# Reordering the second half of an RWKV group turn on three engines

## What was changed

On TensorE the projection of v stands before `reduce(4)` and not behind it, and the projection of r and `mix(4)` stand before `reduce(5)`. On VectorE the small copy of the state column moves from between product 9 and scan 9 to behind the second norm's centring; the addition that signals `head_out` moves from between product 11 and scan 11 to behind scan 11, and the second norm's scale moves ahead of it and of the fourth mix term. On GpSimd each of `add_token(0)` to `add_token(3)` moves from behind the multiply of items 8 to 11 (the first: from ahead of item 8's waits) to between that item's waits and its multiply; `add_token(4)` moves from behind multiply 12 to item 13. Multiplies 9 to 11 wait for product n + 1 before they start; multiplies 14 and 15 wait for one product less.

```diff
--- before.py
+++ after.py
@@ -681,29 +681,28 @@
 
                 wait(pe, "mix_term", f, 12)
                 mix(3)
+                wait(pe, "mixed", f, 3)
+                wait(pe, "k", f, 1)
+                project_half("v", m.xm[2], 0, 2, "v_sum")
+
             if rec:
                 wait(pe, "head_out", i, 1)
                 reduce(4, i)
             if front:
-                wait(pe, "mixed", f, 3)
-                wait(pe, "k", f, 1)
-                project_half("v", m.xm[2], 0, 2, "v_sum")
-
                 wait(pe, "decay_hidden", f, 1)
                 wait(pe, "mix_term", f, 16)
                 for c in range(C):
                     mm = pe.matmul(chunk(4 + c // 2, c % 2), m.low[0:DD, c * P:(c + 1) * P], m.thl[0:DD, :], start=True,
                                    stop=True)
                 mm.then_inc(sem("decay_sum"), 1)
+                wait(pe, "mixed", f, 4)
+                project_half("r", m.xm[3], 0, 3, "r_sum")
+
+                wait(pe, "decay_rate", f, 4)
+                mix(4)
+
             if rec:
                 reduce(5, i)
-            if front:
-                wait(pe, "mixed", f, 4)
-                project_half("r", m.xm[3], 0, 3, "r_sum")
-
-                wait(pe, "decay_rate", f, 4)
-                mix(4)
-
             if back:
                 wait(pe, "ffn_mix", b, 4)
                 if front:
@@ -875,13 +874,11 @@
                 dve.tensor_tensor(xg(g - 1), psum[:, 2:4, 0:2 * N].rearrange("p a (b n) -> p a b n", b=2), xg(g - 1),
                                   ALU.add).then_inc(sem("x1"), 1)
 
-            product(9)
-            if back:
-                dve.tensor_copy(m.xs2[:, :, :, 0], core.st[:, :, 0, ds(g - 1, NB)]).then_inc(sem("state0_in_xs2"), 1)
-            scan(9)
+            step(9)
             if back:
                 wait(dve, "x1", b, 1)
                 m.n2.dve_center(dve, xg(g - 1), b)
+                dve.tensor_copy(m.xs2[:, :, :, 0], core.st[:, :, 0, ds(g - 1, NB)]).then_inc(sem("state0_in_xs2"), 1)
                 ahead(1, dve, "scale", rec, back)
             if front:
                 if rec:
@@ -896,12 +893,13 @@
                 mix_term(2)
                 rest(1, dve, "scale 3", front, rec)
 
-            product(11)
+            step(11)
+            if back:
+                m.n2.scale(dve, b)
             if rec:
                 wait(dve, "r_states_sum", i, 4)
                 wait(dve, "bonus", i, 1)
                 dve.tensor_tensor(half(m.bon, 0), full(6), half(m.bon, 0), ALU.add).then_inc(sem("head_out"), 1)
-            scan(11)
             if front:
                 if rec:
                     wait(dve, "r_sum", i, 2)
@@ -909,8 +907,6 @@
                 if not rec and after.tail:
                     dve.wait_ge(*after.done)
                     columns()
-            if back:
-                m.n2.scale(dve, b)
 
             step(12)
             if back:
@@ -1148,29 +1144,24 @@
                 pool.tensor_tensor(seq(m.xm[x]), seq(m.xm[x]), m.xs[:, :, :, 1:E], ALU.add).then_inc(sem("mixed"), 1)
 
             for n in range(16):
-                if front and n == 8:
-                    add_token(0)
                 if rec:
                     if n % 8 == 0:
                         wait(pool, "r", i, n // 8 + 1)
                     sv = m.ring[n % 4].rearrange("p (h c) (b e) -> p h (c b) e", h=2, b=NB)[:, :, :, 0:L]
                     rb = pairs(m.r, n // 8).unsqueeze(1).broadcast_to([P, 2, 2 * NB, L])
                     wait(pool, "states", i, n + 1)
+                    if n < 15:
+                        wait(pool, "kv", i, n + 2)
+                    elif front:
+                        wait(pool, "kv", f, 1)
+                if front and 8 <= n < 12:
+                    add_token(n - 8)
+                if front and n == 13:
+                    add_token(4)
+                if rec:
                     if n == 13:
                         wait(pool, "kv", i, 16)
-                    elif n > 13 and front:
-                        wait(pool, "kv", f, n - 13)
-                    elif n < 9 or n == 12:
-                        wait(pool, "kv", i, n + 2)
                     pool.tensor_tensor(sv, sv, rb, ALU.mult).then_inc(sem("r_states"), 1)
-                if front and 9 <= n < 12:
-                    if rec:
-                        wait(pool, "kv", i, n + 2)
-                    add_token(n - 8)
-                if front and n == 12:
-                    if rec:
-                        wait(pool, "kv", i, 15)
-                    add_token(4)
 
         turns(pool, body)
 
```

More of the change, by code:

```diff
@@ L697, in body @@
                 mm.then_inc(sem("decay_sum"), 1)
-            if rec:
-                reduce(5, i)
-            if front:
                 wait(pe, "mixed", f, 4)
@@ L705, in body @@
                 mix(4)
+            if rec:
+                reduce(5, i)
             if back:
```

## The program it belongs to

```python
def _block(x, state, ...):
    xa = _ln(x, ln1_w, ln1_b)
    sx = jnp.concatenate([state[:, 1:2] - xa[:, :1], xa[:, :-1] - xa[:, 1:]], axis=1)
    xxx = jnp.tanh((xa + sx * maa_x) @ maa_w1).reshape(b, l, 5, DM)
    xxx = jnp.einsum('blfd,fde->blfe', xxx, maa_w2)
    xm = xa[:, :, None] + sx[:, :, None] * (maa_stack + xxx)
    xk, xw, xv, xr, xg = (xm[:, :, j] for j in range(5))
    w = jnp.exp(-jnp.exp(time_decay + jnp.tanh(xw @ td_w1) @ td_w2)).reshape(b, l, h, s_)
    r, k, v = (xr @ Wr.T), (xk @ Wk.T), (xv @ Wv.T)        # each split into 32 heads of 16
    g = jax.nn.silu(xg @ Wg.T)
    def step(s, rkvw):
        r_t, k_t, v_t, w_t = rkvw
        a = k_t[..., :, None] * v_t[..., None, :]
        out = jnp.einsum('bhi,bhij->bhj', r_t, u * a + s)
        s = a + w_t[..., :, None] * s
        return (s, out)
    _, out = jax.lax.scan(step, s0, rkvw)
    ...                                                      # norm of each head, og
    x1 = x + og * g @ Wo.T
    xc = _ln(x1, ln2_w, ln2_b)
    sx2 = jnp.concatenate([state[:, 0:1] - xc[:, :1], xc[:, :-1] - xc[:, 1:]], axis=1)
    xk2, xr2 = xc + sx2 * ffn_maa_k, xc + sx2 * ffn_maa_r
    rr = jax.nn.sigmoid(xr2 @ Wfr.T)
    kk = jnp.square(jax.nn.relu(xk2 @ Wfk.T))
    return x1 + rr * (kk @ Wfv.T)
```

## Where the time went without the edit

| | |
|---|---|
| time, median of 3 runs | 2982.11 us (2980.37 to 2984.96) |
| profiled execution: own time, span | 2982.11 us, 2980.3 us |
| TensorE (PE) busy | 2767.7 us, 93% |
| VectorE (DVE) busy | 2020.5 us, 68% |
| ScalarE (ACT) busy | 1333.1 us, 45% |
| GpSimd (POOL) busy | 661.0 us, 22% |
| L741 products | x256, 296.2 us, mean 1157 ns |
| L756 scans | x256, 469.5 us, mean 1834 ns |
| L1165 r multiplies | x256, 446.4 us, mean 1747 ns |
| L1148 token adds | x80, 142.8 us, mean 1785 ns |

### One profiled run, no edit

One profiled execution on the slowest core, in us unless ns is written; L12 is line 12 of the kernel. 1 busy time (PEld: TensorE's weight loads), 2 busy tenths in 40 slices (PEclk: granted clock), 3 DMA queues, 4 the chain that ended last, 5 costly groups with the idle time before them and its releaser, 6 DMA issues.

```text
span 2980.3 us, 53530 instructions
## 1 busy us (share of the span) xinstructions
PE 2767.7 (93%) x18016; PEld 2152.9 (72%) x18016; DVE 2020.5 (68%) x4921; ACT 1333.1 (45%) x3438; POOL 661.0 (22%) x436
## 2 busy tenths in 40 slices
PE   7999999987999999689999999999999889999986
PEld 7555555776888888585554555799999778888866
DVE  2878777579999999654555555511101899999992
ACT  0888888553444443253444444332311244444432
POOL 0010101025444444200000000000000444444440
PEclk9999999988999999899999999999999999999988
DMA  2101010323333333300000000201001433333340
GB/s 110 37 25 36 24 36 13 134 62 100 93 90 88 92 94 95 102 28 20 21 20 20 30 20 10 114 22 66 0 0 48 109 95 96 94 89 89 94 125 12
DMA packets 96168, 182.86 MB, mean 61 GB/s; under 512 B 10250, under 2 KB 87626, under 8 KB 92334
## 3 DMA queue, kind: packets, MB, share of 16 engines
q1 hardware_dynamic: 96046, 181.27, 19.7%
HBM read 171.34 MB, written 9.90 MB: 61 GB/s over the span
## 4 chain that ended last, share of the span: by engine, by line
PE 67%; DVE 12%; issue 10%; ACT 8%; POOL 1%; DMA 1%; DVEq 0%; SPq 0%; ACTq 0%; POOLq 0%
PE psum L530 20%; PE psum L318 10%; PE psum L2014 6%; PE psum L1901 4%; PE psum L1372 3%; DVE psum L741 3%; ACT arena L1657 3%; ACT arena L2266 2%; PE psum L1914 2%; PE psum L521 2%; PE psum L1956 2%; PE psum L537 2%; PE psum L1384 2%; PE psum L544 2%; DVE arena L756 2%
## 5 line engine op out<-in xcount | busy, mean ns | idle before, releaser
L530 PEld LDWEIGHTS psum<-arena 128*128 128x128 f32 x4096 | 710.4, 195 | 136.7 <-issue 75.5
L530 PE MATMUL psum<-arena 128*128 128x200 f32 x4096 | 760.9, 343 | 46.3 <-DVE arena L925 22.5
L1165 POOL TENSOR_TENSOR arena<-arena 128x800 f32<-128x800 f32 x256 | 446.4, 1747 | 473.3 <-DVE psum L741 452.1
L756 DVE TENSOR_TENSOR_SCAN arena<-arena,psum 128x808 f32<-128x808 f32 x256 | 469.5, 1834 | 19.1 <-PE psum L521 5.9
L318 PE MATMUL psum<-arena 128*128 128x200 f32 (+1 forms) x1920 | 333.0, 335 | 15.1 <-POOLq L140 13.4
L318 PEld LDWEIGHTS psum<-arena 128*128 128x128 f32 x1920 | 328.5, 192 | 17.5 <-POOLq L140 13.3
L1657 ACT ACTIVATE arena<-arena 100x361 f32<-100x361 f32 x512 | 300.5, 590 | 86.7 <-DVE arena L1584 85.1
L741 DVE TENSOR_TENSOR psum<-arena 128x808 f32<-128x808 f32 x256 | 296.2, 1157 | 5.5
L1148 POOL TENSOR_TENSOR arena<-arena 128x800 f32<-128x800 f32 x80 | 142.8, 1785 | 707.8 <-DVE arena L764 523.0
L1584 DVE CUSTOM_DVE_ANT_0 arena<-psum,arena 100x361 f32<-100x361 f32 x512 | 253.9, 529 | 45.4 <-ACT arena L1657 37.9
L1372 PEld LDWEIGHTS psum<-arena 100*128 100x128 f32 x1536 | 145.9, 141 | 131.1 <-ACT arena L1669 60.3
(11 more groups left out here) (143 smaller groups left out, 3830.4 us busy)
## 6 DMA issues: line engine op xcount, KB each, us to landing
arena<-v_rows SPq DMA_DIRECT2D x512, 202.0 KB, 3.2
arena<-ctxT SPq DMA_DIRECT2D x32, 722.0 KB, 4.2
arena<-L_w SPq DMA_DIRECT2D x10, 1024.0 KB, 8.0
arena<-L_w SPq DMA_DIRECT2D x8, 1152.0 KB, 16.0
v_rows<-arena SPq DMA_DIRECT2D x32, 202.0 KB, 2.1
arena<-L_fc SPq DMA_DIRECT2D x4, 1024.0 KB, 7.9
arena<-L_pj SPq DMA_DIRECT2D x4, 1024.0 KB, 15.6
arena<-xT SPq DMA_DIRECT2D x4, 800.0 KB, 12.0
```

What stands on the lines that cost most here:

```text
L530: mm = pe.matmul(chunk(bank, j), m.W[n][:, k, c * P:(c + 1) * P], src[:, k, :], start=k == 0, stop=k == C - 1)
L756: dve.tensor_tensor_scan(m.ring[n % 4].rearrange("p j e -> p (j e)"), m.we[:, cc].rearrange("p j e -> p (j e)"), m.kv, 0.0, ALU.mult, ALU. ...
L1165: pool.tensor_tensor(sv, sv, rb, ALU.mult).then_inc(sem("r_states"), 1)
```

## Forecast, written ahead of the run

TensorE and VectorE were taken as both nearly full (75.30 and 72.97 of 76.02 us a turn). 1.5 + 0.8 = 2.3 us a turn, over 12 full and about two worth of partial turns, gave 32 us: 3013 us, 2994 to 3034.

## On the chip

The kernel now needs 0.83% more time.

The changed kernel took 3003.28 us (median; 2997.95 to 3005.59), the kernel before 2980.37 us beside it: ratio 1.0083, 95% interval 1.0069 to 1.0096. It is 22.9 us slower, under one per cent, but the interval lies clear of 1.

The account below looks back on a forecast made before the run.

Parts of the forecast that it names:

- a sum of 32 us: Whole kernel: 1.5 + 0.8 = 2.3 us more a turn, over 12 full turns and about two worth of partial ones.
- its larger term: Each turn: 1.5 us lost, from product 12 and the fourth token add coming 1 to 2 us later.
- this thought for the second reduce: TensorE, projection waiting for the fourth token add: the reduce of 0.8 us that stood before it now stands behind.
- Whether product 12 and the fourth add come 1 to 2 us late: End of a turn's chain: longer scale, plus up to 0.9 us if the copy is blocked, delays both 1 to 2 us.
- as allowed for: VectorE's small copy: up to 0.9 us, should it be blocked too.
- 0.5 forecast: GpSimd's third token add: starts some 0.5 us later.
- The step that failed: VectorE, second norm's scale: runs where the GpSimd multiply of 1.74 us stands, so ends about 1.0 us longer than before.
- both overlaps: Later in a turn, VectorE: the shift subtraction meets a GpSimd multiply (up to 1.7 us), and product 0 does too.
- The partial turns: Turns that are not full: counted as about two full turns' worth, at 2.3 us a turn.
- The strongest way to the other side: Freed products 2 and 9 (1.7 us) outweigh new overlaps, TensorE's 0.7 us waits vanish in 14 turns: about 2972 us; faster 0.09.

## Afterwards

### Why the prediction was right in sign and size, and wrong in two of its steps

The forecast was 3013 us, from a sum of 32 us: 2.3 us more in each of twelve full turns and as much as two more for the partial ones. Measured were 3003.28 us (2980.37 before, ratio 1.0083, interval 1.0069 to 1.0096), 22.9 us more, with 1.5 to 2.4 us more in a full turn. That the sum came so near is in part luck: in a turn at full clock its larger term, 1.5 us for a late fourth token add, measured 0.06 us, and waits that it did not price took the place.

**The main cause.** TensorE is full in a turn (75.3 of 76.0 us), and the token adds of GpSimd hold up its projections as soon as they are late or as soon as nothing stands ahead of them to fill the time. The change did both: before the projection of v TensorE now idled 1.14 us instead of 0.30. VectorE was made late by operations that read only SBUF and were moved to where a GpSimd multiply runs: the small copy went from 0.16 to 0.99 us. With VectorE's order alone put back, the kernel took 2983.4 us (ratio 1.0015, interval 1.0004 to 1.0027), so about 20 of the 23 us hang on it, given the new TensorE and GpSimd lists. Moving only that copy, with the rest of VectorE's order as before, took 3005.3 us (1.008); moving only the scale took 3005.2 us (1.0077), the scale then 2.30 us long instead of 0.98. The parts do not add up: with only the copy put back, the kernel was not faster (3011.4 us, 1.0098, where the interval of 1.0078 to 1.0119 overlaps that of the whole change), since the delayed copy had let the scale start 0.06 us ahead of the multiply and now it started 0.26 us behind one.

**TensorE's order.** Put alone into the kernel before, it cost 0.47% (2994.9 us): the wait before the projection of v rose from 0.30 to 1.11 us because the reduce of 0.8 us that had stood there now stood behind. VectorE felt it too, since its scan 12 needs that reduce: it waited 0.38 us for it in a full-clock turn of the changed kernel, 2.04 us in a turn with a fall of the clock, and not at all before. The prediction had this thought for the second reduce, before the projection of r, and its 0.8 us were right; it did not see that the first reduce was moved in the same way, at the third add. TensorE's order was never put back alone in the changed kernel, so what VectorE's moves would cost without it is not measured.

**GpSimd's list.** Added to TensorE's new order with VectorE as before, it took the kernel from 2994.9 to 2983.4 us, because products were freed and the third token add came 0.51 us sooner. That gain made up for most of what TensorE's order had cost; VectorE's moves on top then cost 20 us.

**Whether product 12 and the fourth add come 1 to 2 us late: wrong.** The fourth add started 17.91 us behind the residual add, before 17.85 us, and in the turns at full clock the projection of r started after 19.70 us, before 19.64 us. The small copy was held up as allowed for (0.83 us of up to 0.9), and the third add came 0.39 us later (0.5 forecast). The step that failed is the scale: it was expected to be held up for about 1 us more, but it started 0.06 us ahead of the multiply and took 0.97 us (before 1.43), and the multiply took 2.50 us. With product 9 freed as well, VectorE had made up for the copy by product 12.

What a turn at full clock lost is 0.81 us for the reduce, which now stands behind the projection of r, and 0.63 us of delays of TensorE later on: 0.35 us before reduce 6, for multiply 13 (in the trace VectorE came late there, after a shift subtraction of 2.30 instead of 0.97 us), and 0.28 us around the first norm's variance, for a square whose centring stood behind product 0 (about 1.5 us longer). The prediction named both overlaps and gave them no term. 0.06 + 0.81 + 0.63 = 1.50 us is the measured difference of this turn (77.5 against 76.0).

By the Trainium skill, page "SBUF — State Buffer", section "Who interferes with whom", VectorE and GpSimd share a port pair as an exclusive lock, a VectorE instruction with two SBUF inputs contends there with a GpSimd instruction that reads SBUF, a copy in a two-port mode does so too, and the order of issue decides who is blocked. The traces agree: scale 0.97 us with a multiply of 2.50 us when the scale was 0.06 us ahead, scale 2.30 us with a multiply of 1.75 us when it was 0.29 us behind, in the kernel where only the scale was moved.

**Not foreseen: TensorE's clock.** In four of the six full turns of each layer the granted clock stood at half behind a wait of 1.12 to 1.14 us, and the projection of v took 4.63 instead of 2.97 us. In such a turn the projection of r started 21.21 us behind the residual add, 1.57 us later than before; with the reduce of 0.81 us that makes 2.38 us, the measured difference (78.4 against 76.0), and the later waits did not occur. Against 77.5 us at full clock the six of them that can be read whole hold about 5 us of the 18.7 between the profiles. The clock is an amplifier and not the cause: with the copy put back the turns took 78.3 us nearly without such falls, and with TensorE's order alone they took 76.8 us without and 78.0 with a fall, after the same wait.

**The partial turns: wrong.** The twelve full turns were counted rightly; together they cost 25 us, where 12 x 2.3 = 28 us were forecast. The partial ones were put at 4.6 us more and were 2.3 us less. The two without the output and the second norm of an earlier group took 0.6 and 2.5 us more (72.3 to 72.9 and 71.6 to 74.1 us, from the start of product 8 to the next turn's). The two without a front of a next group became shorter, 61.9 to 59.1 and 61.7 to 59.1 us. There the GpSimd list of before let multiplies 9 to 11 start without waiting for a product. The busy time of VectorE's seven products in that stretch, in the windows view of before and after:

```profile
1203.70:1265.60 61.90, 11.01 (x7) 0.78 0.26 95
```

```profile
1211.50:1270.60 59.10, 7.02 (x7) 0.83 0.28 100
```

The waits that GpSimd gained save 4.0 us of products there. With the GpSimd list of before put back into the changed kernel that stretch took 61.9 us again. The whole kernel took 3007.1 us (1.0088, interval 1.0071 to 1.0105), which is not clear of the 3003.3 us with the new list.

**The strongest way to the other side** was that freed products outweigh the new overlaps. Product 9 and product 2 were freed as said (1.00 instead of 1.32, 1.01 instead of 2.41 us), but the copy and product 0 paid more back, 0.83 + 1.5 us in every full turn, and the shift subtraction 1.3 us more in those at full clock. VectorE's whole busy time in a turn went from 72.97 to 74.38 us at full clock and to 73.24 us with a fall.

What stays open: why, in the kernel with TensorE's order alone, the clock fell behind a wait of 1.11 us and not behind one of 1.12 us. The `head_out` addition was not moved by itself. The kernel with only the copy put back (3011.4 us) and the one with only the scale moved (3005.2 us) differ in that addition alone, but the intervals of their ratios overlap. The VectorE and GpSimd lists with TensorE's order of before are not measured either.

### What to carry to other kernels

Where two engines block each other, a small operation costs what it collides with, not its own length: place SBUF-only operations of VectorE where GpSimd waits. Look in the timeline at which of the two starts first; here a start 0.06 us ahead of GpSimd left VectorE's operation at its own length, and one 0.26 us behind more than doubled it. Undo such moves in groups and one by one; here either of two moves gave the whole loss, undoing one of them alone gained nothing, and a list that was worth 11.5 us was hidden by the loss of another. On a full engine, an independent piece of work that stands in front of a wait is worth its length; before moving it behind, check every wait that it covered, and who needs its result.

### What the runs showed of the hardware that was not expected

- A VectorE copy of 8 elements a partition took 0.99 us beside a GpSimd multiply and 0.16 us otherwise; the time held up is shown as busy time of the copy.
- A nearly full TensorE (75.8 of 77.5 us busy in a turn at full clock) fell to half its granted clock behind a single idle gap of 1.1 us, in six of ten full turns of the changed kernel and in five of ten with TensorE's order alone. Behind a gap of 1.19 us it fell in two of ten with the copy put back and in six of ten with only the scale moved. Before the change and with VectorE's order put back, where the gaps at the projections of v and r were about 0.4 us at most, it fell in none.
